# A row-sum kernel over an 8192 x 8192 adjacency: 32 consecutive rows per partition in place of 8

## The chip, the core and the metric

The kernel runs on one core of one Trainium2 chip. Its time is device microseconds, the median of three runs. A core has a matrix engine (TensorE, PE in the profile, with PEld for its weight loads), a vector engine (VectorE, DVE), a scalar engine (ScalarE, ACT), GpSimd (POOL) and a sync engine (SyncE, SP). Sixteen DMA engines move data between HBM and the on-chip memory of 128 partitions.

## What is computed

```
def reference(x, adj, L0_gnn_t):          # x: 8192 x 64, adj: 8192 x 8192, float32
    h = jnp.maximum(_layernorm(x, axis=-1), 0.0)
    Ax = adj @ h
    outer = 0.01 * jnp.sum(h * Ax, axis=1, keepdims=True)
    return x + (1.0 - 0.1 * h - outer)
```

Each row n of the result needs one number, the sum over m of adj[n, m] * (h[n] . h[m]). The kernel never forms adj @ h: it forms the products h[n] . h[m] on TensorE and lets VectorE multiply them with adj and add up along the row. So all 268 MB of adj pass through the core once, and nothing of it is used twice.

## The kernel before

**Tiles.** A row tile is 128 rows of adj, one on each partition, 8192 columns (32 KB) each, 4.19 MB in all. There are 64 (NT). R rows that follow each other in memory belong to one partition, so the rows of tile t on neighbouring partitions lie R rows apart. Before, R = 8: eight blocks of 8 tiles. Neighbouring partitions then start 8 x 32 KB = 256 KB apart in adj.

**Buffers and rounds.** adj_rows holds four row tiles (SLOTS). Four tiles are a round, so there are 16 rounds (NI), two for each block. A round is loaded in three units (UNITS, line 30), of 3, 3 and 2 half tiles: per partition 48, 48 and 32 KB of consecutive bytes. SP issues the loads and waits, before each, until VectorE has used the columns that it overwrites (`halves_used`, semaphore gram_used, one count for each piece). Rounds 1 and 2 have the first half tile of units 0 and 1 asked for on its own, earlier (`load_late`, LATE in line 32). The last rounds are finer: round 13 by whole row tiles (line 180), rounds 14 and 15 by half tiles and, for the last tile, in four loads (line 186).

**A tile's work.** A tile is six pieces of 1536, 1536, 1024, 1536, 1536 and 1024 columns. For a piece TensorE writes the products into one of three buffers of PSUM (`gram_piece`, line 335; two passes, since h is held as a high and a low part), and VectorE multiplies and sums them in one instruction (`sum_columns`, line 282). VectorE waits for a unit by its semaphore (line 290). The early halves have semaphores of their own, for which ScalarE waits before it lays the weights of that tile (`early_half`, line 461).

**ScalarE** picks the 128 rows of h that are the weights of a tile out of hT with three strided copies (`lay_weights`, lines 413 to 417), once the products of the tile before the last one are done, and finishes each tile (`finish`, line 445): it adds up the six partial sums and adds the result to base, which holds x + 1 - 0.1 h.

**The start.** x comes in seven loads (lines 162 and 420), in quarters of 16 tiles. VectorE and ScalarE normalise it quarter by quarter; the last steps (`normalise`, line 249) split h into parts, TensorE transposes groups of four tiles (`transpose`, line 339), and ScalarE writes each group into hT (`take_hT`, line 406), whose columns stand in the order of the rows of adj. With R = 8 a block's 1024 columns are complete after two groups. The products of piece 0 (columns 0 to 1535) are placed after eight groups in TensorE's order, and wait until four have been taken to hT (line 356).

**The end.** out is stored in four DMAs: tiles 0 to 55 in one DMA after all loads have been issued (line 191, when tile 55 is finished), tiles 56 to 61 (line 193), and the last two one by one from ScalarE's queue (line 454).

Of the kernel before, what the change touches and what calls it, by code (L numbers as in the profile page):

```python
# [5 lines left out]
def gnn_layer(nc: bass.Bass, x: bass.AP, adj: bass.AP, out: bass.AP):  # L6
# [3 lines left out]
    fp32 = mybir.dt.float32  # L10
# [9 lines left out]
    P = 128  # L20
    N, D = x.shape
    R = 8
# [9 lines left out]
    LATE = [(i, n) for i in (1, 2) for n in (0, 1)]  # L32
    MR = NI - 3
# [15 lines left out]
    QB = NB // NQ  # L49
    QT = QB * R  # L50
# [15 lines left out]
    adj_v = adj.rearrange("(b p r) c -> b p (r c)", p=P, r=R)  # L66

    ctx = ExitStack()
    with ctx:
# [9 lines left out]
        base = sb("base", [P, NB, R * D], fp32)  # L79
# [11 lines left out]
        outer = sb("outer", [P, R], fp32)  # L91
# [6 lines left out]
        def bank(n):  # L98
            b = BANKS - TB + n % TB
            return gram[:, b * BANK:(b + 1) * BANK]  # L100

# [33 lines left out]
        def _(sp):  # L135
            def load(b, i, n, first=0):

                begin, halves = UNITS[n]
                c, end = (begin + first) * HC, (begin + halves) * HC
                sp.dma_start(adj_rows[:, c:end],  # L140
                             adj_v[b, :, i * SLOTS * N + c:i * SLOTS * N + end]).then_inc(unit_loaded[n], 16)
# [5 lines left out]
            def load_late(b, i, n):  # L147
                begin, halves = UNITS[n]
                halves_used(b, i, begin + 1)
                c = begin * HC  # L150
                sp.dma_start(adj_rows[:, c:c + HC],
                             adj_v[b, :, i * SLOTS * N + c:i * SLOTS * N + c + HC]).then_inc(early_loaded[b * RB + i, n], 16)
                halves_used(b, i, begin + halves)
                load(b, i, n, 1)

            def load_round(b, i):
                for n, (begin, halves) in enumerate(UNITS):
                    halves_used(b, i, begin + halves)
                    load(b, i, n)
# [7 lines left out]
            for b, i in ((0, 1), (1, 0)):  # L167
                load_late(b, i, 0)
                load_late(b, i, 1)
                halves_used(b, i, 2 * SLOTS)  # L170
                load(b, i, 2)
            load_round(1, 1)
            with sp.Fori(2, NB - 2) as b:
                for i in range(RB):
                    load_round(b, i)
            load_round(NB - 2, 0)

            for k in range(SLOTS):
                halves_used(NB - 2, 1, 2 * k + 2)
                sp.dma_start(adj_rows[:, k * N:(k + 1) * N],  # L180
                             adj_v[NB - 2, :, (SLOTS + k) * N:(SLOTS + k + 1) * N]).then_inc(row_loaded[k], 16)
            for r in range(R):
                k = r % SLOTS
                halves_used(NB - 1, r // SLOTS, 2 * k + 2)
                for j, (c, w) in enumerate(TAIL_LOADS[r]):
                    sp.dma_start(adj_rows[:, k * N + c:k * N + c + w],
                                 adj_v[NB - 1, :, r * N + c:r * N + c + w]).then_inc(piece_loaded[k][j], 16)
# [327 lines left out]
```

## Time and profile before

| | us |
|---|---|
| three runs, median | 640.08 |
| lowest and highest | 639.33, 640.75 |
| the profiled execution, its own time | 640.86 |
| its span, first to last instruction | 639.0 |

VectorE is busy for 606.8 us of the span (95%), TensorE for 555.6 (87%), ScalarE for 141.1 (22%), GpSimd for 14.5 (2%). The DMA engines moved 272.68 MB at 427 GB/s in the mean and are busy in nearly every slice. The mean granted clock of TensorE is 0.984. A line of the timeline gives start, duration, engine, line, operation and tiles, and in brackets how long the engine sat idle before it and what released it. A line on DMA issues gives how many there were in a stretch, their size and the median time from issue to landing.

### The profile page before, as it was taken

Reading aid. Unit: us, or ns where it says so; the run is one execution under the profiler, and the core shown is the slowest. Engines: PE = TensorE matmul, PEld = TensorE weight load, DVE = VectorE, ACT = ScalarE, POOL = GpSimd, SP = SyncE. Lnnn points to the kernel's source line nnn. Section 1 sums busy time; section 2 is a strip of 40 time slices with the busy share of each in tenths; the row PEclk is TensorE's granted clock in tenths of the full one; section 3 lists DMA queues with packets and bytes.
Section 4 is the critical chain, followed back from the end, with each engine's and each line's share of the span. In section 5 each row is a group of like instructions: output and inputs, shape, how many; then the busy total and the mean of one; then the engine's idle time right before and its main releaser. Section 6 shows DMA issues by size and latency. Waiting matters only on the chain.

```text
span 639.0 us, 7220 instructions
## 1 busy us (share of the span) xinstructions
PE 555.6 (87%) x2112; PEld 380.4 (60%) x2112; DVE 606.8 (95%) x810; ACT 141.1 (22%) x409; POOL 14.5 (2%) x14
## 2 busy tenths in 40 slices
PE   0689999999988899888998888889888899999996
PEld 0566666666655566565666656566555666666664
DVE  7989999999999899898998989899898999999998
ACT  3442212221221122121221221221211221222121
POOL 0070000000000000000000000000000000000000
PEclk9799999999999999999998999989999999999999
DMA  9999999999999999999999999999999999999998
GB/s 371 443 409 406 438 443 429 437 431 416 449 434 419 443 420 433 447 437 425 434 438 425 438 437 426 437 418 441 437 429 431 420 441 439 415 426 428 432 425 324
DMA packets 11845, 272.68 MB, mean 427 GB/s; under 512 B 1472, under 2 KB 1600, under 8 KB 3776
## 3 DMA queue, kind: packets, MB, share of 16 engines
q1 hardware_dynamic: 11120, 271.78, 99.1%
q10 hardware_dynamic: 720, 0.85, 0.4%
q14 instruction: 4, 0.03, 0.0%
q8 instruction: 1, 0.02, 0.0%
HBM read 270.53 MB, written 2.10 MB: 427 GB/s over the span
## 4 chain that ended last, share of the span: by engine, by line
PE 39%; DMA 36%; DVE 17%; issue 6%; DVEq 1%; ACT 0%; SPq 0%
PE gram L335 38%; DMA adj_rows<-adj 36%; DVE adj_rows L282 14%; PE gram L347 1%; DVE total L228 1%; DVEq L282 1%; DVE h L229 1%; DVE squares L234 1%; DMA base<-x 1%; DVE h L251 0%; ACT hT L411 0%; DVE hilo L261 0%; DVEq L291 0%; DVE hilo L260 0%; SPq L140 0%
## 5 line engine op out<-in xcount | busy, mean ns | idle before, releaser
L282 DVE SCALAR_TENSOR_TENSOR adj_rows<-adj_rows,gram 128x1536 f32<-128x1536 f32 (+1 forms) x384 | 577.2, 1573 | 24.5 <-PE gram L335 14.4
L335 PE MATMUL gram<-hT,weights 128*128 128x512 f32 x2048 | 544.7, 410 | 56.1 <-DVE adj_rows L282 53.1
L335 PEld LDWEIGHTS gram<-hT,weights 128*128 128x128 f32 x2048 | 370.6, 190 | 229.0 <-DVE adj_rows L282 157.5
L415 ACT CAST weights<-hT 128x128 fp32r (+1 forms) x64 | 27.5, 430 | 344.6 <-PE gram L335 330.7
L447 ACT ACTIVATE unread<-partial 128x6 f32 (+1 forms) x63 | 13.1, 208 | 113.2 <-DVE adj_rows L282 113.1
L282 DVE DVE_READ_ACCUMULATOR adj_rows<-adj_rows,gram (+1 forms) x384 | 32.1, 83 | 0.0
L347 PE MATMUL gram<-ident,hilo 128*128 128x128 f32 x64 | 11.8, 350 | 22.0 <-DVE hilo L261 21.4
L417 ACT CAST weights<-hT 64x128 fp32r (+1 forms) x64 | 28.4, 444 | 0.7
L416 ACT CAST weights<-hT 64x128 fp32r (+1 forms) x64 | 28.4, 444 | 0.7
L347 PEld LDWEIGHTS gram<-ident,hilo 128*128 128x128 f32 x64 | 9.8, 182 | 24.0 <-issue 19.0
L451 ACT ACTIVATE base<-base,outer (+1 forms) x63 | 22.0, 349 | 7.2
L447 ACT ACTIVATION_READ_ACCUMULATOR unread<-partial 128x1 f32 x63 | 11.7, 186 | 0.0
L411 ACT CAST hT<-gram 128x512 fp32r<-128x512 f32 x16 | 8.9, 587 | 11.0 <-PE gram L347 11.0
L209 POOL TENSOR_TENSOR base<-base,h 128x1024 f32<-128x1024 f32 x4 | 9.6, 2398 | 0.3
L228 DVE TENSOR_REDUCE total<-base 128x16 f32<-128x1024 f32 x4 | 4.9, 1214 | 3.2 <-DMA base<-x 3.2
L261 DVE TENSOR_TENSOR hilo<-h,hilo 128x512 f32<-128x512 f32 x8 | 5.5, 692 | 0.3
L398 ACT ACTIVATE gram<-h 128x1024 f32<-128x1024 f32 x4 | 4.1, 1027 | 7.1 <-DVE h L229 7.1
L229 DVE SCALAR_TENSOR_TENSOR h<-total,base 128x1024 f32<-128x1024 f32 x4 | 4.9, 1225 | 0.1
L205 POOL TENSOR_SCALAR h<-h 128x1024 f32<-128x1024 f32 x4 | 4.2, 1051 | 33.8 <-DVE hilo L261 33.6
L251 DVE SCALAR_TENSOR_TENSOR h<-h,newton 128x1024 f32<-128x1024 f32 x4 | 4.9, 1222 | 0.1
L234 DVE TENSOR_REDUCE squares<-gram 128x16 f32<-128x1024 f32 x4 | 4.8, 1221 | 0.0
L260 DVE TENSOR_SCALAR hilo<-h 128x512 int32<-128x512 int32 x8 | 3.4, 424 | 1.0 <-PE gram L347 0.9
(19 smaller groups left out, 6.2 us busy)
## 6 DMA issues: line engine op xcount, KB each, us to landing
adj_rows<-adj SPq DMA_DIRECT2D x22, 6144.0 KB, 24.8
adj_rows<-adj SPq DMA_DIRECT2D x21, 4096.0 KB, 25.1
adj_rows<-adj SPq DMA_DIRECT2D x18, 2048.0 KB, 25.4
out<-base SPq DMA_DIRECT2D x1, 1792.0 KB, 31.1
adj_rows<-adj SPq DMA_DIRECT2D x1, 1536.0 KB, 26.2
adj_rows<-adj SPq DMA_DIRECT2D x1, 1280.0 KB, 28.9
base<-x SPq DMA_DIRECT2D x3, 256.0 KB, 3.9
base<-x ACTq DMA_DIRECT2D x3, 256.0 KB, 4.2
```

What stands on the lines that cost most here:

```text
L209: nc.gpsimd.tensor_tensor(b_q, b_q, h[:, q, :, :], ALU.add).then_inc(base_ready, 1)
L228: chain(nc.vector.reduce_sum(total[:, q, :], x_q, AX.X))
L229: nc.vector.scalar_tensor_tensor(out=h[:, q, :, :], in0=over_features(total[:, q, :]), scalar=1.0 / D, in1=x_q, op0=ALU.mult, op1=ALU.subt ...
L234: nc.vector.reduce_sum(squares[:, q, :], sq(q), AX.X).then_inc(squares_summed, 1)
L282: return nc.vector.scalar_tensor_tensor(out=a, in0=a, scalar=-R_CONST, in1=products, op0=ALU.mult, op1=ALU.mult, accum_out=accum)
L335: ins = nc.tensor.matmul(out_j, weights[:, k % 2, s, :], hT[:, c + j:c + j + BANK], start=(s == 0), stop=(s == 1))
L347: ins = nc.tensor.transpose(bank(n)[:, r * P:(r + 1) * P], rows, ident[:, :])
L415: nc.scalar.copy(weights[:, r % 2, 0, :], rows[:, b, r, :])
L416: nc.scalar.copy(weights[0:D, r % 2, 1, :], rows[D:2 * D, b, r, :])
L417: nc.scalar.copy(weights[D:2 * D, r % 2, 1, :], rows[0:D, b, r, :]).then_inc(weights_ready, 1)
L447: nc.scalar.activation(unread[:, 0:NP], partial[:, b * R + r, :], ACT.Copy, accum_out=outer[:, r:r + 1]).then_inc(outer_ready, 1)
L451: nc.scalar.activation(y, y, ACT.Identity, bias=outer[:, r:r + 1]).then_inc(out_ready, 1)
```

## The change

R becomes 32: two blocks (NB = 2) of 32 tiles, so eight rounds (RB) lie in a block and neighbouring partitions start 1 MB apart in adj. The bytes and the columns of each unit stay as they are. With that:

- x comes in five loads: quarter 0 in two halves of 2 KB per partition, as before, the other three quarters in one load each, 4 KB per partition. SP issues three of them (four before) and ScalarE two (three before).
- out is stored by block: tiles 0 to 31 in one DMA of 8 KB per partition, tiles 32 to 61 in one of 7.5 KB, both on SP's queue behind all loads; the second waits for tile 61. The last two tiles go as before.
- hT: a block is 4096 columns and complete only after eight groups, so piece 0 waits until eight groups have been taken (four before); piece 1 (up to column 3071) needs no wait of its own. `take_hT` writes runs of four values 128 bytes apart (32 before), and `lay_weights` reads values 128 bytes apart (32 before).
- early parts: in round 1 unit 0 asks for two half tiles early (one before), unit 1 for one as before; in round 2 unit 0 asks for two (one before) and unit 1 for none (one before).
- round 12 is loaded by whole row tiles, as round 13 was and is.

```diff
-    R = 8
+    R = 32
...
-    LATE = [(i, n) for i in (1, 2) for n in (0, 1)]
-    MR = NI - 3
+    LATE = {(1, 0): 2, (1, 1): 1, (2, 0): 2}
+    WR = 2
+    MR = NI - 2 - WR
...
-            def load_late(b, i, n):
+            def load_late(b, i, n, early):
                 begin, halves = UNITS[n]
-                halves_used(b, i, begin + 1)
...
+                halves_used(b, i, begin + early)
+                c, end = begin * HC, (begin + early) * HC
+                sp.dma_start(adj_rows[:, c:end], adj_v[b, i, :, c:end]).then_inc(early_loaded[b * RB + i, n], 16)
                 halves_used(b, i, begin + halves)
-                load(b, i, n, 1)
...
+                load(b, i, n, early)
...
-            for q in range(NQ):
-                end = q * QB + 1 if q < NQ - 1 else NB
-                sp.dma_start(base[:, q * QB:end, :], x_v[:, q * QB:end, :]).then_inc(x_loaded[q], 16)
...
+            for q, first, end in ((0, 0, QT // 2), (1, QT, 2 * QT), (NQ - 1, (NQ - 1) * QT, NT)):
...
-            sp.wait_ge(out_ready, NT - R)
-            sp.dma_start(out_v[:, 0:NB - 1, :], base[:, 0:NB - 1, :]).then_inc(stored, 16)
-            sp.wait_ge(out_ready, NT - 2)
-            sp.dma_start(out_v[:, NB - 1, 0:(R - 2) * D], base[:, NB - 1, 0:(R - 2) * D]).then_inc(stored, 16)
+            for b in range(NB):
+                end = R if b < NB - 1 else R - 2
+                sp.wait_ge(out_ready, b * R + end)
+                sp.dma_start(out_v[:, b, 0:end * D], of_tiles(b * R, b * R + end)).then_inc(stored, 16)
...
             pe.wait_ge(weights_ready, 1)
-            pe.wait_ge(hT_ready, UQ)
+            pe.wait_ge(hT_ready, R // 4)
             gram_piece(0, 0)
             for n in range(2 * UQ, 3 * UQ):
                 transpose(n)
-            pe.wait_ge(hT_ready, 2 * UQ)
             gram_piece(0, 1)
```

SP's queue at the start, from the loads of round 0 to the last load of round 3 before it enters its loop. A shape is partitions x columns; 4096 columns are a half tile. Before:

```order
L140 DMA adj_rows<-adj 128x12288 x2
L140 DMA adj_rows<-adj 128x8192
L151 DMA adj_rows<-adj 128x4096 [waits gram_used]
L140 DMA adj_rows<-adj 128x8192 [waits gram_used]
L151 DMA adj_rows<-adj 128x4096 [waits gram_used]
L140 DMA adj_rows<-adj 128x8192 [waits gram_used] x2
L151 DMA adj_rows<-adj 128x4096 [waits gram_used]
L140 DMA adj_rows<-adj 128x8192 [waits gram_used]
L151 DMA adj_rows<-adj 128x4096 [waits gram_used]
L140 DMA adj_rows<-adj 128x8192 [waits gram_used] x2
```

The same place now:

```order
L143 DMA adj_rows<-adj 128x12288 x2
L143 DMA adj_rows<-adj 128x8192
L153 DMA adj_rows<-adj 128x8192 [waits gram_used]
L143 DMA adj_rows<-adj 128x4096 [waits gram_used]
L153 DMA adj_rows<-adj 128x4096 [waits gram_used]
L143 DMA adj_rows<-adj 128x8192 [waits gram_used] x2
L153 DMA adj_rows<-adj 128x8192 [waits gram_used]
L143 DMA adj_rows<-adj 128x4096 [waits gram_used]
L143 DMA adj_rows<-adj 128x12288 [waits gram_used]
L143 DMA adj_rows<-adj 128x8192 [waits gram_used]
```

The first request for round 1 was for half a tile and is now for a whole one, and the half tile comes second; in round 2 the early half of unit 1 is gone.

TensorE at the first two pieces of products, with the transposes ahead of them and between them (L347 and L352 are transposes, L335 and L340 products). Before:

```order
L347 MATMUL gram<-ident,hilo 128x128 [waits hT_ready]
L347 MATMUL gram<-ident,hilo 128x128 x3
L335 MATMUL gram<-hT,weights 128x512 [waits hT_ready,weights_ready,squares_summed]
L335 MATMUL gram<-hT,weights 128x512 x5
L347 MATMUL gram<-ident,hilo 128x128 [waits hT_ready,split]
L347 MATMUL gram<-ident,hilo 128x128 x3
L347 MATMUL gram<-ident,hilo 128x128 [waits hT_ready]
L347 MATMUL gram<-ident,hilo 128x128 x3
L347 MATMUL gram<-ident,hilo 128x128 [waits hT_ready,split]
L347 MATMUL gram<-ident,hilo 128x128 x3
L347 MATMUL gram<-ident,hilo 128x128 [waits hT_ready]
L347 MATMUL gram<-ident,hilo 128x128 x3
```

The same place now:

```order
L352 MATMUL gram<-ident,hilo 128x128 [waits hT_ready]
L352 MATMUL gram<-ident,hilo 128x128 x3
L340 MATMUL gram<-hT,weights 128x512 [waits hT_ready,weights_ready,squares_summed]
L340 MATMUL gram<-hT,weights 128x512 x5
L352 MATMUL gram<-ident,hilo 128x128 [waits hT_ready,split]
L352 MATMUL gram<-ident,hilo 128x128 x3
L352 MATMUL gram<-ident,hilo 128x128 [waits hT_ready]
L352 MATMUL gram<-ident,hilo 128x128 x3
L352 MATMUL gram<-ident,hilo 128x128 [waits hT_ready,split]
L352 MATMUL gram<-ident,hilo 128x128 x3
L352 MATMUL gram<-ident,hilo 128x128 [waits hT_ready]
L352 MATMUL gram<-ident,hilo 128x128 x3
```

Nothing moves in TensorE's order. What differs is the count for which the first product waits: four groups in hT before, all eight transposed so far now.

## Rows read from the trace of the kernel before

**Rows 1.** The page, busy time of the engines, and the slices of 16 us

```profile
PE 555.6 (87%) x2112; PEld 380.4 (60%) x2112; DVE 606.8 (95%) x810; ACT 141.1 (22%) x409; POOL 14.5 (2%) x14
...
GB/s 371 443 409 406 438 443 429 437 431 416 449 434 419 443 420 433 447 437 425 434 438 425 438 437 426 437 418 441 437 429 431 420 441 439 415 426 428 432 425 324
```

**Rows 2.** Chain that ended last, in order of time: start us, us, what

```profile
28.99 2.52 PE gram L335 x6
...
33.78 1.40 PE gram L335 x6
...
195.24 24.80 DMA adj_rows<-adj
...
466.56 24.93 DMA adj_rows<-adj
...
592.06 31.12 DMA adj_rows<-adj
...
636.80 0.22 DVE base L326
```

**Rows 3.** Timeline of DVE: the first piece of tile 16

```profile
181.51 1.75 DVE L282 SCALAR_TENSOR_TENSOR adj_rows<-adj_rows,gram 128x1536 f32<-128x1536 f32 x1 [1.31 <-DMA adj_rows<-adj]
```

**Rows 4.** The stretches: us, busy of each engine, PEclk, DMA share, GB/s

```profile
28.00:32.00 4.00, 4.00 (x17) 3.32 (x16) 3.66 (x6) 1.19 (x3) 0.00 (x0) 0.58 0.96 418
...
40.00:60.00 20.00, 19.20 (x77) 13.58 (x76) 19.86 (x27) 3.96 (x12) 9.11 (x5) 1.00 1.00 414
...
340.00:380.00 40.00, 35.71 (x137) 24.82 (x136) 37.49 (x53) 7.81 (x24) 0.00 (x0) 0.98 1.01 434
...
520.00:560.00 40.00, 37.59 (x144) 25.29 (x143) 40.00 (x53) 8.51 (x27) 0.00 (x0) 1.00 0.99 425
```

**Rows 5.** Timeline of PE at the start of the products

```profile
25.16 3.82 PE L347 MATMUL gram<-ident,hilo 128*128 128x128 f32 x16 [4.21 <-DVE hilo L261]
28.64 2.87 PE L335 MATMUL gram<-hT,weights 128*128 128x512 f32 x6
31.34 1.04 PE L347 MATMUL gram<-ident,hilo 128*128 128x128 f32 x8
```

**Rows 6.** Timeline of ACT: the eighth group taken, weights of tile 1

```profile
29.02 0.59 ACT L411 CAST hT<-gram 128x512 fp32r<-128x512 f32 x1 [0.27 <-PE gram L347]
...
39.05 0.46 ACT L417 CAST weights<-hT 64x128 fp32r<-64x128 f32 x1
```

**Rows 7.** Timeline of DVE: last splits, pieces 0 and 2 of tile 0, tile 1

```profile
32.49 0.43 DVE L260 TENSOR_SCALAR hilo<-h 128x512 int32<-128x512 int32 x1 [0.73 <-PE gram L347]
...
34.89 1.75 DVE L282 SCALAR_TENSOR_TENSOR adj_rows<-adj_rows,gram 128x1536 f32<-128x1536 f32 x1
...
39.51 1.22 DVE L282 SCALAR_TENSOR_TENSOR adj_rows<-adj_rows,gram 128x1024 f32<-128x1024 f32 x1 [1.19 <-PE gram L335]
...
42.55 0.08 DVE L282 DVE_READ_ACCUMULATOR adj_rows<-adj_rows,gram  x1
...
45.37 1.75 DVE L282 SCALAR_TENSOR_TENSOR adj_rows<-adj_rows,gram 128x1536 f32<-128x1536 f32 x1
```

**Rows 8.** Timeline of SP: start us, us, issues

```profile
2.61 1.43 SPq L140 DMA_DIRECT2D adj_rows<-adj  x3
40.77 0.33 SPq L151 DMA_DIRECT2D adj_rows<-adj  x1
49.97 0.33 SPq L140 DMA_DIRECT2D adj_rows<-adj  x1
54.47 0.33 SPq L151 DMA_DIRECT2D adj_rows<-adj  x1
...
619.53 8.29 SPq L193 DMA_DIRECT2D out<-base  x1
```

**Rows 9.** DMA issues of five stretches, from 3.5, 40, 49, 88 and 0 us: KB, us to landing

```profile
adj_rows<-adj SPq DMA_DIRECT2D x1, 4096.0 KB, 44.7
...
adj_rows<-adj SPq DMA_DIRECT2D x1, 2048.0 KB, 12.4
...
adj_rows<-adj SPq DMA_DIRECT2D x1, 4096.0 KB, 14.8
...
adj_rows<-adj SPq DMA_DIRECT2D x1, 2048.0 KB, 18.1
...
base<-x SPq DMA_DIRECT2D x1, 256.0 KB, 3.0
```

**Rows 10.** DMA issues of three stretches, from 1.7, 602.45 and 630 us: KB, us to landing

```profile
base<-x SPq DMA_DIRECT2D x1, 512.0 KB, 7.4
...
out<-base SPq DMA_DIRECT2D x1, 1792.0 KB, 31.1
...
out<-base ACTq DMA_DIRECT2D x1, 32.0 KB, 1.5
```

**Rows 11.** Timeline of DVE at the end: first piece after the last wait

```profile
623.02 0.08 DVE L282 DVE_READ_ACCUMULATOR adj_rows<-adj_rows,gram 128x1 f32 x1
623.20 1.75 DVE L282 SCALAR_TENSOR_TENSOR adj_rows<-adj_rows,gram 128x1536 f32<-128x1536 f32 x1
```

**Rows 12.** The waits in total: us, times, longest

```profile
ACT weights L415 <- PE gram L335: 330.7, 60, 8.4
```

More of the change, by code:

```diff
@@ L48, in gnn_layer @@
     NQ = 4
-    QB = NB // NQ
-    QT = QB * R
+    QT = NT // NQ
     NU = NT // 4
@@ L100, in bank, with of_tiles @@
             return gram[:, b * BANK:(b + 1) * BANK]
+        def of_tiles(first, end):
+            return base[:, first * D:end * D]
         x_loaded = [sem(f"x_loaded{q}") for q in range(NQ)]
@@ L165, in _, with load_unit @@
+            def load_unit(b, i, n):
+                begin, halves = UNITS[n]
+                halves_used(b, i, begin + halves)
+                load(b, i, n)
+            for q, first, end in ((0, 0, QT // 2), (1, QT, 2 * QT), (NQ - 1, (NQ - 1) * QT, NT)):
+                b = first // R
+                sp.dma_start(of_tiles(first, end),
+                             x_v[:, b, (first - b * R) * D:(end - b * R) * D]).then_inc(x_loaded[q], 16)
             for n in range(len(UNITS)):
                 load(0, 0, n)
[L167 to L187, printed above, removed]
@@ L190, in _ @@
-            sp.wait_ge(out_ready, NT - R)
-            sp.dma_start(out_v[:, 0:NB - 1, :], base[:, 0:NB - 1, :]).then_inc(stored, 16)
-            sp.wait_ge(out_ready, NT - 2)
-            sp.dma_start(out_v[:, NB - 1, 0:(R - 2) * D], base[:, NB - 1, 0:(R - 2) * D]).then_inc(stored, 16)
+            for g in range(1, 4):
+                for n in range(len(UNITS)):
+                    if (g, n) in LATE:
+                        load_late(g // RB, g % RB, n, LATE[g, n])
+                    else:
+                        load_unit(g // RB, g % RB, n)
@@ new lines, in _ @@
+            for b, first, end in ((0, 4, RB), (1, 0, MR - RB)):
+                with sp.Fori(first, end) as i:
+                    for n in range(len(UNITS)):
+                        load_unit(b, i, n)
+            for g in range(MR, MR + WR):
+                b, i = g // RB, g % RB
+                for k in range(SLOTS):
+                    halves_used(b, i, 2 * k + 2)
+                    c, end = k * N, (k + 1) * N
+                    sp.dma_start(adj_rows[:, c:end], adj_v[b, i, :, c:end]).then_inc(row_loaded[k], 16)
@@ new lines, in _ @@
+            for t in range(len(TAIL)):
+                i, k = RB - len(TAIL) // SLOTS + t // SLOTS, t % SLOTS
+                halves_used(NB - 1, i, 2 * k + 2)
+                for j, (c, w) in enumerate(TAIL_LOADS[t]):
+                    c, end = k * N + c, k * N + c + w
+                    sp.dma_start(adj_rows[:, c:end], adj_v[NB - 1, i, :, c:end]).then_inc(piece_loaded[k][j], 16)
+            for b in range(NB):
+                end = R if b < NB - 1 else R - 2
+                sp.wait_ge(out_ready, b * R + end)
+                sp.dma_start(out_v[:, b, 0:end * D], of_tiles(b * R, b * R + end)).then_inc(stored, 16)
@@ L411, in take_hT, with lay_weights @@
                 nc.scalar.copy(dst, src).then_inc(hT_ready, 1)
[L413 to L421 removed]
+            def lay_weights(b, i, k):
+                rows = hT[:, :].rearrange("k (b p i r) -> k b i r p", r=SLOTS, i=RB, p=P)
+                nc.scalar.copy(weights[:, k % 2, 0, :], rows[:, b, i, k, :])
+                nc.scalar.copy(weights[0:D, k % 2, 1, :], rows[D:2 * D, b, i, k, :])
+                nc.scalar.copy(weights[D:2 * D, k % 2, 1, :], rows[0:D, b, i, k, :]).then_inc(weights_ready, 1)
+            for q, first, end in ((0, QT // 2, QT), (2, 2 * QT, 3 * QT)):
+                b = first // R
+                act.dma_start(of_tiles(first, end),
+                              x_v[:, b, (first - b * R) * D:(end - b * R) * D]).then_inc(x_loaded[q], 16)
             act.wait_ge(eps_ready, 1)
```

117 lines of the change are left out of this document (50 added, 67 removed).

## The prediction, made before the changed kernel was run

> **What bounds the kernel now.** I read the busy times first: VectorE works for 606.8 us of 639.0 and the DMA engines in every slice, so two resources lie within a few per cent of each other [rows 1]. Busy shares can't say which of them sets the end, so I went to the chain in order of time. In its middle stand long pieces "DMA adj_rows<-adj", one in each round of four tiles: the first lands at 195.24 + 24.80 = 220.04 us, the one seven rounds later at 466.56 + 24.93 = 491.49 [rows 2]. That is 38.78 us for a round of 16.78 MB, 433 GB/s, or 9.69 us a tile. VectorE needs less: tile 1 starts at 45.37 and tile 16 would start at 180.2, fifteen tiles later, had it not waited 1.31 us for its data until 181.51 [rows 3, 7]: 8.98 us a tile. So from 181 us on VectorE waits for data, about 3 us a round, and the stream of adj sets the pace.
>
> The end is set the same way, though it doesn't look so. After 507 us VectorE hardly waits. But its last wait, 0.1 us before 623.20, is for a load that was issued at 592.06 and landed at 623.18 [rows 2, 11]: the second half of tile 62. Behind it lie one half tile and one tile, 4.49 + 8.98 = 13.5 us, and 623.20 + 13.5 is 636.7, where the last addition stands (636.80). The rule for every term below is therefore: what delays the arrival of tile 62's second half delays the end one for one, and what only helps VectorE gives nothing. VectorE trails the last load by 3.8 us, and that is its minimum with these last loads, since one half tile and one tile after that wait are 13.5 us of work, against one tile, 9.7 us, still to arrive.
>
> **How much the stream has lost.** At 491.49 us 49.5 tiles have landed. At 9.69 us each they would take 480 us, and the 2.1 MB of x another 4.9, from the first bytes at about 2 us: 487. So some 5 us are lost, all of it before 181 us, since by the same sum the 17.5 tiles of 181.5 would have been there at 176.5. Two places are seen. First, x: its last load is issued at about 2.1 us and lands 7.4 us later, at 9.5 [rows 10]; at 433 GB/s it would have been done some 1.2 us sooner, allowing 1.5 us for the completion, which is what the last 32 KB store takes in all [rows 10]. Second, the first refill. The four tiles of round 0 have landed at 3.6 (the third of three issues from 2.61) + 44.7 = 48.3 us, the first early half at 40.77 + 12.4 = 53.2 (4.9 us later, as the rate wants it), but the next whole tile, asked for at 49.97, at 64.8 [rows 8, 9]. That is 11.6 us for a tile that needs 9.7: a hole of 1.9 us. The stretch from 40 to 60 us shows it as 414 GB/s against 434 later [rows 4].
>
> **Start of the products: +0.6 us.** The first product stood at about 28.98 us, right behind the transposes (25.16 + 3.82) [rows 5]. Now it waits until the eighth group is in hT, which ends at 29.02 + 0.59 = 29.61 [rows 6]. TensorE's order is fixed, so the 0.63 us reach all the later transposes. VectorE already waits for these (0.73 us at 32.49, 1.19 us for piece 2 at 39.51) [rows 7], so nothing swallows the delay: tile 0 ends at 46.0 instead of 45.37. Bounds: 0.3, if TensorE's clock rises at the same time as before and part of the piece that ran at 420 ns a matmul then runs at 233 [rows 2]; and 1.9, if the pause holds the clock down. At the lower level sixteen transposes took 3.82 us, at the higher eight take 1.04 [rows 5], so every eight that stay slow cost 0.9. I take 0.6, the pause itself.
>
> **The refill in new portions: +0.35 us.** The first request now waits for the whole of tile 0 and asks for a whole tile. VectorE is done with it at 45.4 + 0.6 = 46.0. What does a request cost when the queue is about to run dry? The row for it is the one at 49.97: 14.8 us, less its own 9.7, is 5.1. The new one lands at 46.0 + 5.1 + 9.7 = 60.8, and the half tile behind it, asked for at 50.6, at 65.7. The same 5.5 tiles had landed at 64.8. That is +0.9 with the 0.6 of the start in it, so +0.3 to +0.35 of its own. Bounds: the nearest cheaper row is the first x load, landed 3.0 us after its issue with at least 0.6 us of transfer in it [rows 9], so 2.4 of delay; then the tile lands at max(48.3, 46.0 + 2.4) + 9.7 = 58.1 and the half at 63.0, 1.8 us before 64.8. The upper bound is a second hole like the first, +1.9. The later requests have room: asked at about 55, 64 and 73 us, when what is queued goes on landing until 66, 70 and 80. The lost early half of unit 1 in round 2 comes at 90 us, where a load already took 18.1 us from issue to landing [rows 9], and costs nothing.
>
> **x in 4 KB packets: 0.** It may give back half of the 1.2 us, and SP issues one load fewer (0.4 us). But it only brings forward the landing of round 0, from 48.3 to perhaps 47.5, and the refill behind it hangs on VectorE's 46.0 and not on that. Quarter 0 comes as before, so VectorE starts as before; quarter 1, as one load, may come 0.3 us late, or not. If the refill has no hole, the gain is kept: bounds -1.0 and +0.3.
>
> **Round 12 in whole row tiles: +0.3 us.** It takes 2 to 3 us of waiting from VectorE, but the end hangs on the load of tile 62, so this is worth 0 by the rule above; it is cover only for a stream that comes earlier. Its price is the rate: when whole rows are in flight, from 520 to 560 us, the stretch shows 425 GB/s against 434 [rows 4]. On three tiles' worth (the last unit was one already) 2% is 0.6 us. By landings it is less: 13.5 tiles from 491.49 to 623.18 took 131.7 us, 0.9 more than at 9.69, so 0.2 for three. I take 0.3, with bounds 0 and 0.6.
>
> **Stores, weights, copies: 0.** out is the same 2.1 MB, behind all loads on SP's queue both times; the 1792 KB issued at 602.5 landed at 633.6 [rows 10], and the block of tiles 32 to 61, now asked for at 619.5 [rows 8] behind the same queue, ends where the old one did, 1.5 us ahead of the last store. Were that cover gone, up to 1 us of the last store would show. The strided copies of ScalarE hide in its 330.7 us of waiting for TensorE [rows 12]. At the start the weights of tile 1 are ready at 39.5 [rows 6] and wanted at about 42.6, when the third piece's successor has freed a buffer [rows 7], so they may take three times their 0.45 us. The early waits of ScalarE block only the weights of a tile that is a tile away.
>
> The sum is 0.6 + 0.35 + 0.3 = +1.25 us, on 640.86 of the profiled execution 642.1, and on the median of 640.08, which lies 0.8 lower, **641.3 us**.
>
> **Rival 1, the hole closes (637.9).** The old portions, a half tile and then a whole one 9.2 us later, may have been the very cause of the hole: a half tile is 4.9 us of stream. A whole tile asked for 2.3 us ahead of the end of round 0 may suffice. Then the 5.5 tiles land at 63.0 or, with x's gain, at 62.4, which is 2.4 us earlier; round 12 by rows lets VectorE follow; +0.3 for the rows leaves -2.1. It decides at a delay of 2.3 us from request to stream. For it speaks the x row (2.4), against it the row at 49.97, of equal size and 15 us away in time.
>
> **Rival 2, partitions 1 MB apart slow the stream (652, slower).** The sixteen engines read at the same time from addresses that are apart by multiples of 256 KB, and by 1 MB afterwards. No row shows a slower pitch; against it speaks that the stream holds 433 GB/s with power-of-two distances now, round after round. The price by rows: if the rate of all rounds fell as it does in the stretch with whole rows, 425 for 434, 2%, the 560 us of stream after 60 us would grow by 11 us; at the 414 of the worst stretch by 27. It decides when a round takes over 38.9 us, since the lower limit is VectorE's 35.9. The Trainium skill, in "DMA: Bandwidth & Descriptors", section "Latency and other measured facts", says that copies between HBM tensors of 16 KiB rows fall with the pitch, from 214 GB/s in full to 207 at 512 KiB and 164 at 2 MiB. Half way between these, taken for reads alone, would be an estimate of 13% on the stream, 75 us. By that page the change would be a large loss; those are copies that read and write HBM, and its chance is part of this rival's.
>
> **Rival 3, the clock (642.6, slower).** TensorE's granted clock is 0.58 of full speed in the mean of 28 to 32 us, so at its lower level for most of it [rows 4]. If the 0.6 us pause keeps it there for one product and eight transposes more, the start costs 1.9 instead of 0.6.
>
> **Rival 4, nothing reaches the end (640.1).** Early delays may be filled again: if the hole is not where the stream loses, the later start is swallowed by the 2 us of queue.
>
> **How the numbers follow.** Forecast 0.38, rival 1 0.28, rival 2 0.10, rival 3 0.12, rival 4 0.12. A measurement of this kernel can tell about 0.2%, 1.3 us, from no change; the forecast of +1.25 stands just at that line, so it gives 0.24 to "same" and 0.14 to "slower". With rival 1 (0.24 faster, 0.04 same), rival 2 (slower), rival 3 (0.10 slower, 0.02 same) and rival 4 (0.10 same, 0.02 faster) this makes 0.26 faster, 0.40 same, 0.34 slower. The range has to reach rival 1 with its bound of -1.0 for x below, and rival 3 with the upper bounds of the refill and the rows above: 637.0 to 645.0. It leaves out rival 2 and little else.
>
> **What would show it.** Right: the first product of piece 0 at about 29.7 us; tile 0's end at 46.0; first refill issued then and landed at 60 to 61 us; rounds in the middle 38.8 us apart; VectorE without waits in round 12 but with several small ones in rounds 14 and 15, the last 13.5 us before the end. Wrong: a first refill that lands at 58 (rival 1); rounds over 39 us apart or fewer GB/s in every slice (rival 2); transposes of over 200 ns after 32 us (rival 3); strided copies far above 0.45 us, which I have at nothing.

## The result, and the profile after: 1% slower

The changed kernel takes 647.12 us (median of five, 644.63 to 647.26) against 640.08: a ratio of 1.0098, with a 95% interval of 1.0087 to 1.0108. The forecast was 641.3, the range ended at 645.0. The profiled execution is one of the fastest of the five, 644.63 us with a span of 642.9, so the profile first shows the smaller part of the loss, 3.8 us. The slices of the page that answer to [rows 1]:

```profile
GB/s 338 425 418 395 438 436 427 426 416 431 448 428 426 434 419 444 432 434 425 434 441 422 442 425 426 440 424 439 434 425 430 431 434 432 420 431 427 425 427 314
```

Of the first four slices, three are well below those of before (371 443 409 406) and one is above; their sum is 53 lower, and 53 x 16 us at 430 GB/s are 2.0 us of stream. The later slices go up and down by 10 to 20 GB/s in either kernel, so they can't be compared one by one. The chain in order of time, as in [rows 2]:

```profile
197.97 24.79 DMA adj_rows<-adj
...
431.23 24.38 DMA adj_rows<-adj
...
594.24 32.80 DMA adj_rows<-adj
```

The load that landed at 220.04 lands at 222.76, 2.7 us later; tile 62's second half at 627.04, 3.9 us later. In the middle a round takes what it took (from 222.76 to 455.61 are six, 38.8 us each). The last waits of VectorE have the form that was foretold, a few small ones and then 13.5 us of work, which answers to [rows 11]:

```profile
617.27 1.75 DVE L286 SCALAR_TENSOR_TENSOR adj_rows<-adj_rows,gram 128x1536 f32<-128x1536 f32 x1 [0.97 <-DMA adj_rows<-adj]
622.17 1.75 DVE L286 SCALAR_TENSOR_TENSOR adj_rows<-adj_rows,gram 128x1536 f32<-128x1536 f32 x1 [0.32 <-DMA adj_rows<-adj]
627.07 1.75 DVE L286 SCALAR_TENSOR_TENSOR adj_rows<-adj_rows,gram 128x1536 f32<-128x1536 f32 x1 [0.32 <-DMA adj_rows<-adj]
```

So the end still hangs on the stream, and most of what the stream lost, 2.7 of 3.9 us, is lost before 223 us. The timeline there, DVE, PE and SP, answers to [rows 5, 7, 8]:

```profile
5.21 1.22 DVE L232 TENSOR_REDUCE total<-base 128x16 f32<-128x1024 f32 x1 [4.33 <-DMA base<-x]
...
30.91 1.61 PE L340 MATMUL gram<-hT,weights 128*128 128x512 f32 x6 [0.77 <-ACT hT L416]
...
35.89 1.75 DVE L286 SCALAR_TENSOR_TENSOR adj_rows<-adj_rows,gram 128x1536 f32<-128x1536 f32 x1
...
46.48 0.33 SPq L153 DMA_DIRECT2D adj_rows<-adj  x1
```

VectorE begins on x at 5.21 instead of 4.06: the first quarter of x itself is late. The first product waits 0.77 us, but then takes 1.6 us instead of 2.9. The first request stands at 46.48, when tile 0 ends (46.0 was foretold). The landing of the last unit of round 0, and that of the first request (the issues from 3.5 and 40 us on, as in [rows 9]):

```profile
adj_rows<-adj SPq DMA_DIRECT2D x1, 4096.0 KB, 46.7
...
adj_rows<-adj SPq DMA_DIRECT2D x1, 4096.0 KB, 13.7
```

Round 0 has landed at 50.4, not 48.3, and the refill follows 9.8 us later, at 60.2, without a hole. So the hole of 1.9 us that the kernel before had there is gone, and most of the 2.1 us by which round 0 is late is given back: 5.5 tiles have landed at 65.4 instead of 64.8. The stretches:

```profile
10.00:30.00 20.00, 7.47 (x32) 6.12 (x32) 19.41 (x29) 8.77 (x15) 0.00 (x0) 1.00 0.97 393
60.00:140.00 80.00, 75.16 (x286) 50.57 (x285) 80.00 (x107) 17.39 (x54) 0.00 (x0) 1.00 1.01 428
140.00:220.00 80.00, 72.62 (x273) 49.54 (x272) 76.60 (x103) 16.67 (x51) 0.00 (x0) 0.98 1.00 432
220.00:610.00 390.00, 348.73 (x1310) 238.34 (x1310) 369.31 (x491) 78.70 (x246) 0.00 (x0) 0.98 1.00 431
```

The same stretches of before:

```profile
10.00:30.00 20.00, 8.63 (x35) 7.32 (x36) 19.35 (x31) 8.37 (x15) 0.00 (x0) 0.86 1.00 433
60.00:140.00 80.00, 75.28 (x286) 50.55 (x285) 80.00 (x109) 17.69 (x54) 0.00 (x0) 1.00 1.01 435
140.00:220.00 80.00, 73.14 (x278) 49.12 (x276) 76.31 (x102) 17.64 (x54) 0.00 (x0) 1.00 1.00 432
220.00:610.00 390.00, 348.63 (x1309) 238.11 (x1309) 370.61 (x493) 80.27 (x245) 0.00 (x0) 0.98 1.00 431
```

Two losses are seen here: 40 GB/s over 20 us (1.9 us of stream) and 7 over 80 us (1.3 us). From 140 us on the rates agree to 1 GB/s, which over 480 us can still hide 1.1 us.

From 10 to 30 us nothing but round 0 is in flight, all asked for by 4.2 us. The engines are busy (0.97) and move 9% less: packets that take longer, not a missing request.

### The profile page after: what moved, and what is told of

Read it like the earlier page. It is cut to its first block, busy times and chain, and to the rows that moved or that the text cites. A ratio compares the mean times of both kernels' runs of the same rounds, so it can differ in the third digit from the quotient of the medians.

```text
span 642.9 us, 7247 instructions
## 1 busy us (share of the span) xinstructions
PE 555.4 (86%) x2112; PEld 380.8 (59%) x2112; DVE 607.1 (94%) x810; ACT 138.5 (22%) x409; POOL 14.5 (2%) x14
## 4 chain that ended last, share of the span: by engine, by line
PE 43%; DMA 36%; DVE 12%; issue 7%; DVEq 1%; ACT 0%; SPq 0%
PE gram L340 42%; DMA adj_rows<-adj 36%; DVE adj_rows L286 9%; PE gram L352 1%; DVEq L286 1%; DVE total L232 1%; DMA base<-x 1%; DVE h L233 1%; DVE squares L238 1%; ACT hT L416 0%; DVE h L255 0%; DVE hilo L265 0%; DVEq L295 0%; DVE hilo L264 0%; SPq L143 0%
## 5 line engine op out<-in xcount | busy, mean ns | idle before, releaser
L340 PE MATMUL gram<-hT,weights 128*128 128x512 f32 x2048 | 544.1, 409 | 59.1 <-DVE adj_rows L286 55.2
L340 PEld LDWEIGHTS gram<-hT,weights 128*128 128x128 f32 x2048 | 371.1, 190 | 231.5 <-DVE adj_rows L286 158.4
L352 PE MATMUL gram<-ident,hilo 128*128 128x128 f32 x64 | 11.8, 350 | 23.2 <-DVE hilo L265 22.5
L423 ACT CAST weights<-hT 64x128 fp32r (+1 forms) x64 | 27.5, 429 | 0.7
L422 ACT CAST weights<-hT 64x128 fp32r (+1 forms) x64 | 27.3, 427 | 0.7
L352 PEld LDWEIGHTS gram<-ident,hilo 128*128 128x128 f32 x64 | 9.7, 180 | 25.0 <-issue 19.9
```

Source lines behind the costliest of these rows:

```text
L340: ins = nc.tensor.matmul(out_j, weights[:, k % 2, s, :], hT[:, c + j:c + j + BANK], start=(s == 0), stop=(s == 1))
L352: ins = nc.tensor.transpose(bank(n)[:, r * P:(r + 1) * P], rows, ident[:, :])
L422: nc.scalar.copy(weights[0:D, k % 2, 1, :], rows[D:2 * D, b, i, k, :])
L423: nc.scalar.copy(weights[D:2 * D, k % 2, 1, :], rows[0:D, b, i, k, :]).then_inc(weights_ready, 1)
```

## The experiments

Each median stands against the kernel before on the same chip, measured beside it (639.7 to 639.9 us). From one chip to another the changed kernel itself differs: 647.12 us above, 645.53 in e12. Where a text below names theories A to H, the expectation printed with the run says what each is.

### First group: the distance, or the rest

**e1**: the kernel before with adj's rows 1 MB apart.

```diff
-    adj_v = adj.rearrange("(b p r) c -> b p (r c)", p=P, r=R)
+    adj_v = adj.rearrange("(b p i k) c -> b i p (k c)", p=P, i=8, k=SLOTS)
...
-            with sp.Fori(2, NB - 2) as b:
+            for b in range(2, NB - 2):
```

> The kernel before with one thing changed: the loads of adj take rows that lie 1 MB apart between neighbouring partitions, 256 KB before (so the rows are not those of the tile, and the numbers of the output are not the reference's); x, out, requests, packet sizes as before. Theory A (the distance of 1 MB makes the DMA engines collide while they run in step, at the start and after an irregular request): 644 to 647 us, unit 0 of round 0 landed at 25 us or later instead of 24.1, packets of 48 KB slower than in the middle until about 30 us, and no loss in the middle (38.8 us a round). Theory B (the late start: x in longer pieces and the later first product): 640.1 us, as before. Theory C (the new requests and row tiles): 640.1 us.

642.65 us, 1.0047 (1.0034 to 1.0060). The distance alone costs 2.9 us, less than theory A's 4 to 7, and theories B and C are not enough. The early stretches are slow as in the changed kernel:

```profile
10.00:30.00 20.00, 8.41 (x38) 7.12 (x39) 19.39 (x30) 8.57 (x16) 0.00 (x0) 0.91 0.96 386
60.00:140.00 80.00, 75.45 (x287) 50.78 (x286) 80.00 (x107) 17.11 (x53) 0.00 (x0) 1.00 1.01 430
```

But here too the hole at the refill takes up part of it. The whole tile asked for at 48.79 us took this long (the issue from 48.5 us on):

```profile
adj_rows<-adj SPq DMA_DIRECT2D x1, 4096.0 KB, 15.7
```

So 5.5 tiles have landed at 64.5, 0.3 us before the 64.8 of the kernel before. Against e7 below, a profile of the old distance whose hole was smaller (63.4), it is 1.1 us late. Where the rest of the 2.9 us goes is taken up in the next section.

**e2**: the changed kernel with 256 KB again, all else new.

```diff
-    adj_v = adj.rearrange("(b p i k) c -> b i p (k c)", p=P, i=RB, k=SLOTS)
+    adj_w = adj.rearrange("(b p i k) c -> b i p (k c)", p=P, i=2, k=SLOTS)
```

> The changed kernel with one thing undone: the loads of adj take rows 256 KB apart between partitions (not those of the tile, so the output's numbers are not the reference's). Theory A: the loss goes, 640 to 641.5 us, unit 0 of round 0 landed by 24.2 us, first products still late by about 1 us. Theory B: 645 to 647 us, as the changed kernel. Theory C: 645 to 647 us.

643.35 us, 1.0051 (1.0038 to 1.0064): 3.5 us of loss without the distance, so the distance is at most half the story. (Here, as in e1, SP's loops over the rounds are written out.) From 10 to 30 us it moves 433 GB/s again. But there is a new hole:

```profile
10.00:30.00 20.00, 7.16 (x31) 6.07 (x32) 19.42 (x29) 8.54 (x15) 0.00 (x0) 1.00 1.00 433
44.00:52.00 8.00, 7.73 (x32) 5.41 (x31) 8.00 (x11) 1.95 (x6) 7.67 (x5) 1.00 0.63 245
```

The DMA engines are idle for over a third of 8 us. Here the first product took 2.90 us, not 1.61, and the first request for round 1 came at 48.35 us:

```profile
31.23 2.90 PE L344 MATMUL gram<-hT,weights 128*128 128x512 f32 x6 [0.77 <-ACT hT L420]
...
48.35 0.33 SPq L157 DMA_DIRECT2D adj_rows<-adj  x1
```

**e3**: x in loads of 8 tiles.

```diff
-            for q, first, end in ((0, 0, QT // 2), (1, QT, 2 * QT), (NQ - 1, (NQ - 1) * QT, NT)):
+            for q, first, end in ((0, 0, QT // 2), (1, QT, 3 * QT // 2), (2, 2 * QT, 5 * QT // 2),
+                                  (3, 3 * QT, 7 * QT // 2), (3, 7 * QT // 2, NT)):
```

> The changed kernel with x in loads of 8 tiles (2 KB per partition) in the order of before, still 8 KB apart. If longer pieces behind the first load hold it up, the first sum over x starts at 4.1 us instead of 5.2, and tile 0 ends at 45.3 instead of 46.4; if it is the distance of x's rows, it stays at 5.2. Theory A: the end hardly moves, 644 to 647 us. Theory B: the end comes 1 us sooner than that of the changed kernel.

646.25 us, 1.0094 (1.0081 to 1.0108), and the first sum at 4.77 us. So of x's 1.15 us about 0.4 may come from the long pieces behind the first load and 0.7 from somewhere else (one profile of this kernel; the nine others with x's pieces 8 KB apart stand at 5.10 to 5.61). The end does not measurably move. Its profile also has the slow first product, 2.90 us, and the first request at 47.73.

**e4**: the changed kernel with the requests and row tiles of before.

```diff
-    LATE = {(1, 0): 2, (1, 1): 1, (2, 0): 2}
-    WR = 2
+    LATE = {(1, 0): 1, (1, 1): 1, (2, 0): 1, (2, 1): 1}
+    WR = 1
```

> The changed kernel with the requests of before: one half tile early in units 0 and 1 of rounds 1 and 2, and only round 13 by row tiles. Theory A: 644 to 648 us, and where collisions fall may differ. Theory B: no change against the changed kernel. Theory C: 641 to 643 us.

644.18 us, 1.0071 (1.0055 to 1.0087): 2.9 us less than the changed kernel's first median and 1.3 less than that of e12, where the intervals overlap. So what the requests and round 12 are worth here isn't settled, and the parts do not simply add up.

### Second group: each of the other parts alone

**e5**, the requests, and **e6**, round 12 by row tiles, on the kernel before:

```diff
-    LATE = [(i, n) for i in (1, 2) for n in (0, 1)]
+    LATE = {(1, 0): 2, (1, 1): 1, (2, 0): 2}
...
-    MR = NI - 3
+    WR = 2
+    MR = NI - 2 - WR
```

> The kernel before with the new early requests alone (a whole tile first, then a half; no early half of unit 1 in round 2); rows 256 KB apart, x, products and round 12 as before. Theory D (the new requests cost by themselves, above all unit 1 of round 2, which now comes as one request of 48 KB a partition at 102 us; in the run with everything but the distance it landed 1.5 us late): 641.5 to 643.5 us. Theory A2 (the requests cost nothing; what the distance does not explain is x and the late first product): 639.8 us.

> The kernel before with round 12 in whole row tiles alone. All theories: the end hangs on tile 62's second half, so 639.8 us within 0.6; the prediction had +0.3 for it.

e5: 640.08 us, 1.0004 (0.9996 to 1.0013), no cost that can be told from none. e6: 640.79 us, 1.0014 (1.0005 to 1.0023), 0.9 us, three times my term and a little above the bound of 0.6, though its interval (0.3 to 1.5 us) holds both.

**e7**, the later first product, on the kernel before:

```diff
-            pe.wait_ge(hT_ready, UQ)
+            pe.wait_ge(hT_ready, 2 * UQ)
```

> The kernel before with the first product waiting for eight groups in hT instead of four, alone. Theory D: the delay of 0.6 us is swallowed at the refill or by a faster clock for the first product, 639.8 to 640.4 us. Theory A2: +1 us or more, 641 us.

640.35 us, 1.0010 (1.0001 to 1.0019), 0.1 to 1.2 us. The pause of 0.77 us is there, and in the profiled execution the product then took 1.62 us, so VectorE's first piece stood at 34.84, as before.

**e8**, 16 rows for each partition, with the requests and row tiles of before and the first product again behind four groups:

```diff
-    R = 32
+    R = 16
```

> The changed kernel with R = 16: four blocks, rows 512 KB apart, each quarter of x one block of memory that is read in one piece except for quarter 0, first product after four groups, and the requests and row tiles of before. Theory A (collisions grow with the distance): between the run with 256 KB and that with 1 MB, 640 to 642.5 us, unit 0 of round 0 landed between 24.1 and 25.2 us. If only 1 MB collides: 639 to 640.5 us.

640.43 us, 1.0010 (1.0001 to 1.0019); its stretch from 10 to 30 us moves 433 GB/s:

```profile
10.00:30.00 20.00, 8.29 (x36) 7.07 (x37) 19.38 (x30) 8.66 (x16) 0.00 (x0) 1.00 1.00 433
```

At 512 KB the loss of 1 MB is not there.

So no part but the distance costs more than 0.9 us alone (x follows in e15), and e2 has all of them and loses 3.5. What e2 shows and none of them alone does is the hole of 245 GB/s at 44 to 52 us.

### Third group: the clock and the dry queue

**e9** keeps TensorE at work in its wait ahead of the fifth group; **e10** does it on e5, **e11** on e2; **e12** is the changed kernel once more.

```diff
-            for n in range(2 * UQ):
+            for n in range(UQ):
+                transpose(n)
+            for _ in range(16):
+                nc.tensor.transpose(gram[:, 4 * BANK:4 * BANK + P], ident[:, :], ident[:, :])
+            for n in range(UQ, 2 * UQ):
                 transpose(n)
```

> The changed kernel with 16 transposes of the identity added on TensorE, into a bank that nobody reads, in the 4.2 us in which it waits between the fourth and fifth group. Theory E (the changed kernel has two courses: the first product at the higher clock, 1.6 us, and the refill just in time, 644.6 us; or at the lower clock, 2.9 us, then the first request comes at 48 us, after the queue has run dry, 647.2 us): with the clock kept up the first product starts by 30 us and takes 1.6 us, tile 0 ends by 45.5, and no run is near 647; median 642.5 to 644.7 us. Theory F (the two courses have another cause, as where adj lies in memory): the median stays at 646 to 647 us.

> The changed kernel once more, for the second course and beside the three others on one chip. Theory E: times in two groups, near 644.6 and 647.2 us; where the profiled execution is one of the upper group, its first product takes 2.9 us, the first request for round 1 comes at 47.5 us or later, and the stretch from 44 to 52 us is far below 430 GB/s with the DMA engines partly idle. Theory F: an upper profile with the first product at 1.6 us.

e9: 642.92 us, 1.0046 (1.0033 to 1.0059), none of five runs above 643.53. e12 on the same chip: 645.53 us, 1.0078 (1.0058 to 1.0097), six runs from 642.5 to 647.2, spread rather than in two groups as theory E had it. Its profile is of the run of 647.2 us. First the timeline of PE and of SP:

```profile
30.79 2.90 PE L340 MATMUL gram<-hT,weights 128*128 128x512 f32 x6 [0.77 <-ACT hT L416]
...
48.43 0.33 SPq L153 DMA_DIRECT2D adj_rows<-adj  x1
```

And its stretches:

```profile
28.00:32.00 4.00, 3.23 (x12) 2.54 (x12) 3.86 (x7) 1.76 (x3) 0.00 (x0) 0.50 1.08 467
...
44.00:52.00 8.00, 7.73 (x32) 5.42 (x31) 8.00 (x11) 1.95 (x6) 7.67 (x5) 1.00 0.72 261
```

The first product takes 2.90 us, at a granted clock of 0.50, the lower level (1.2 GHz). In the first profile the same stretch had this:

```profile
28.00:32.00 4.00, 3.23 (x15) 2.45 (x14) 3.83 (x8) 1.82 (x4) 0.00 (x0) 1.00 0.99 418
```

The same instructions took 1.61 us there, at a granted clock of 1.00 (2.4 GHz). The row of the granted clock alone doesn't settle it, though: in e2 and e3 the product took 2.90 us with 1.00 in that stretch. What I go by is the time of the instructions. What follows in e12 is 1.9 us of delay on VectorE's first piece (37.84 for 35.89), a first request at 48.43 instead of 46.48, and a queue that has run dry: 261 GB/s with the engines 0.72 busy, and the tile landed 13.1 us after its request, at 61.5. With the clock held up, as the timeline of PE in e9 shows, the product takes 1.62 us:

```profile
29.59 1.62 PE L340 MATMUL gram<-hT,weights 128*128 128x512 f32 x6 [0.82 <-ACT hT L420]
```

The first request then stands at 45.18, and the stretch moves 410 GB/s:

```profile
44.00:52.00 8.00, 7.47 (x30) 5.19 (x30) 8.00 (x12) 1.60 (x6) 5.39 (x3) 1.00 0.99 410
```

> The kernel before with the new requests and the same 16 transposes: the candidate for a kernel faster than both. Theory E: the first whole tile is asked for at 43 us, well ahead of 48.3, no slow stretch behind it, and always the course of the best runs of the requests alone: 638.5 to 639.6 us. Theory F: 640 us, as the requests alone.

639.71 us, 0.9998 (0.9989 to 1.0007), no gain over the kernel before, though in its profile 5.5 tiles have landed 1.9 us sooner (62.9). Nothing tried here beats the kernel before.

> The changed kernel with adj's rows 256 KB apart (not those of the tile, so the output's numbers are not the reference's) and the 16 transposes. Theory E: what was left without the distance, 3.4 us, came from the late first request; with it early, 639.5 to 641 us. Theory F: 642.5 to 643.5 us, as without the transposes.

642.13 us, 1.0037 (1.0023 to 1.0052): theory E, which had 639.5 to 641, falls short. Against e2 the transposes are worth 1.2 us here, with intervals that overlap, where they were worth 2.6 between e12 and e9. Between e9 and e11 the distance is worth only 0.8 us, again with intervals that overlap, and 2.3 us are still unexplained.

### Fourth group: what was left

**e13** is e11 with x read as before, in 2 KB pieces that lie end to end; **e14** is e11 with `(2, 1): 1` put back into LATE; **e15** is the kernel before with the new loads of x; **e16** is e9 with the LATE and WR of e4.

```diff
-    x_v = x.rearrange("(b p r) d -> p b (r d)", p=P, r=R)
+    x_v = x.rearrange("(b p r) d -> p b (r d)", p=P, r=8)
```

> The changed kernel with adj's rows 256 KB apart, the 16 transposes, and x read as before: seven loads, 2 KB pieces that lie end to end in memory (rows of x and adj are not those of the tile, so the output's numbers are not the reference's). Theory G (x's pieces 8 KB apart make the first load 1.2 us late, and that delays the first request): the first sum over x starts at 4.1 us instead of 5.3, tile 0 ends at 44.2, and the time falls from 642.1 to 640.0-640.8 us. Theory H (the rest is the 48 KB request in round 2): 641.5 to 642.3 us.

640.71 us, 1.0015 (1.0006 to 1.0024). The first sum is back at 4.02 us, and the median is 1.4 us lower than that of e11, as theory G had it. But its path is not the one of theory G, which had tile 0 ending at 44.2. The transposes and the first request, in e13:

```profile
25.13 3.70 PE L356 MATMUL gram<-ident,hilo 128*128 128x128 f32 x16 [1.98 <-DVE hilo L269]
...
45.18 0.33 SPq L157 DMA_DIRECT2D adj_rows<-adj  x1
```

and the first request in e11:

```profile
45.34 0.33 SPq L157 DMA_DIRECT2D adj_rows<-adj  x1
```

The earlier x was lost again behind transposes that ran slowly (3.70 us for sixteen; in e11 the first eight of them took 1.09), and the request comes only 0.16 us sooner. Until 99 us the landings of e11 and e13 agree to 0.2 us. They part at the 48 KB request of round 2, issued at 99.24 in e11 and 99.08 in e13, first e11:

```profile
adj_rows<-adj SPq DMA_DIRECT2D x1, 6144.0 KB, 19.8
```

then e13:

```profile
adj_rows<-adj SPq DMA_DIRECT2D x1, 6144.0 KB, 18.9
```

That is where theory H looked, and e13 has this request as e11 has it. So x's pieces lower the median, by an interval that just touches, and the two profiles do not show how.

> The changed kernel with adj's rows 256 KB apart (not those of the tile, so the output's numbers are not the reference's), the 16 transposes, and the early half of unit 1 in round 2 given back. Theory H: the slow stretch after 100 us goes, 11 tiles have landed 0.9 us sooner, 641 us. Theory G: 642.1 us, no change.

641.12 us, 1.0028 (1.0018 to 1.0039): 1.0 us less than e11 in the median, with intervals that overlap, on another chip. The stretches, of e11:

```profile
60.00:140.00 80.00, 75.20 (x286) 50.69 (x285) 80.00 (x109) 17.36 (x54) 0.00 (x0) 1.00 1.01 432
```

and of e14:

```profile
60.00:140.00 80.00, 75.15 (x286) 50.58 (x285) 80.00 (x109) 17.40 (x54) 0.00 (x0) 1.00 1.01 436
```

The direction is that of theory H, but the difference is no proof: e13 and e5, which lack the same half, move 435 and 434 GB/s there, and e15, which has it, 431. So H is left open.

> The kernel before with the new loads of x alone: quarter 0 in 2 KB pieces, the others in 4 KB, all 8 KB apart between partitions (rows of x that are not those of the tile, so the output's numbers are not the reference's). Theory G: the first sum starts at 5.2 us instead of 4.06; the first request comes a microsecond later but is for half a tile and still in time, so 640 to 641 us. Theory H: 639.8 us, and the first sum at 4.1 us.

640.02 us, 1.0006 (0.9997 to 1.0015), with the first sum at 5.44. The late x is real, and costs nothing that can be measured in the kernel before, whose first request is for half a tile and stands here at 41.98.

> The changed kernel with the 16 transposes and the requests and row tiles of before. If the requests cost only through the late start, this equals the changed kernel with the transposes, 642.9 us; if they cost by themselves, 641.5 to 642.2 us. Both theories: above 641 us, because of the 1 MB.

642.40 us, 1.0040 (1.0026 to 1.0053), 0.5 us below e9, with intervals that overlap: once the clock is out of it, the requests and round 12 show no difference that can be told from none.

## Why the prediction was wrong

**The step that failed first: 1 MB between partitions had no term in the sum.** It was left to rival 2, and alone it costs 2.9 us (e1), more than the whole +1.25 that was forecast. The second is the start of the products, whose sum took one course of TensorE where the kernel has two.

**The model of the end held.** The changed kernel ends 13.5 us after the landing of tile 62's second half (627.07 to 640.57), as foretold. In e16 VectorE no longer waits for that load, so there the stream and VectorE set the end together.

**"x in 4 KB packets: 0 ... Quarter 0 comes as before" failed.** Its bounds were -1.0 and +0.3. Quarter 0 has the same size but its pieces lie 8 KB apart and longer ones follow; the first sum stood 1.15 us late. Alone that costs nothing measurable (e15); in the kernel with the new requests the median falls by 1.4 us without it (e11 to e13, whose intervals just touch), by a path that stays open.

**"Start of the products: +0.6" had the pause right and left out what a late start does.** The pause is there (0.77 us). In the first profile the product behind it ran at the higher clock and more than paid for it; in e12 it ran at the lower, and piece 0 of VectorE came at 37.84, 2.95 us after that of before. Of these 2.95 us 1.04 are x's, so the start itself cost 1.9, the upper bound of the forecast. Rival 3 named the clock and priced it at +1.3 us, with a chance of 0.12. Its sign, transposes of over 200 ns after 32 us, is there in e12 (sixteen in 3.24 us). It left out what comes next: a first request at 48.4, just before round 0 has landed (49.3) and too late to keep the queue full. Holding the clock up took 2.6 us off the median on one chip (e12 to e9; here too the intervals just touch), and 1.2 without the distance (e2 to e11).

**"The refill in new portions: +0.35" fitted the profile** (60.8 and 65.7 foretold, 60.2 and 65.4 found) by luck. The forecast had round 0 landed at 48.3 and then a hole of 2.8 us; the run had round 0 at 50.4 and no hole. A request 3.9 us ahead of the last landing is in time (so is that of e5, 4.3 us ahead), and the delay of 5.1 us that the forecast took from one row is too long: where the queue is dry, the tile took 13.1 us (e12) and 12.2 (e2) from its request, 3.4 and 2.5 beyond its own 9.7. The term was also priced at one start, and the kernel's start varies by 2 us. The lost early half of round 2, which I had at nothing, may cost up to 1.0 us in the late kernel (e14); in the kernel before it costs nothing (e5).

**Rival 2 had one cause and the wrong shape.** I gave 1 MB a chance of 0.10 and a price of 11 us, a rate lower in all rounds, and left it out of the sum. The rounds in the middle keep their 38.8 us (38.9 in e1). The distance shows plainly from 10 to 30 us: 386 to 420 GB/s in the seven profiles with 1 MB (420 in e12, 393 in the first profile of the same kernel), 433 to 435 in those of all others. The median of e1 has it at 2.9 us. Not all of this is lost in that stretch, as the landings below show. The Trainium skill, "DMA: Bandwidth & Descriptors", section "Latency and other measured facts", has copies at a pitch of 2 MiB at 164 of 214 GB/s; for loads at 1 MB the runs here agree in direction and are far from it in size, 0.47% of the time instead of the 13% estimated. (A rate 13% lower would make 560 us longer by some 85, not by the 75 that the prediction has.)

**Round 12 by row tiles: +0.3** came out as 0.9 us (e6), with 0.3 at the edge of the interval.

One place in the profiles puts the parts side by side: VectorE's first piece of the same tile, which waits for its load in every kernel, so that its start is where the stream stands (one profile each, with the time of that execution):

```
before  234.79 (640.86)   changed  237.49 (644.63)   again (e12)     239.05 (647.20)
e1      235.25 (642.59)   e9       236.26 (642.40)   e16             235.73 (642.12)
e2      237.30 (644.05)   e11      235.60 (642.11)   e13 234.57 (641.17)  e14 234.50 (641.08)
e5      233.04 (639.25)   e7       233.50 (639.58)   e15             234.66 (640.77)
```

The kernels that differ from before in one part other than the distance stand at 233.0 to 234.7, no later than before. In the changed kernel 2.7 of 3.8 us, in e12 4.3 of 6.3, are lost by this place. From there to the end of the execution it is 406.1 to 406.2 us in before, e5, e7, e9 and e15, 406.5 to 406.8 in e2, e11, e13 and e14 (their execution times exceed the profile's span by 2.1 to 2.2 us, the others' by 1.8 to 1.9, so some 0.3 of it is not in the stream), and 407.1 to 408.2 in e1, the changed kernel and e12. So a smaller loss comes late in three of the seven profiles with 1 MB; e3, e4, e9 and e16, which have it too, stand at 406.1 to 406.4.

The landings say where the rest goes (in us, issue and time to landing added; the last two columns from the chains of the profiles):

| | 5.5 tiles | 11 tiles | 13.5 tiles | load of the wait near 220 us | tile 62's second half |
|---|---|---|---|---|---|
| before | 64.8 | 118.3 | 142.4 | 220.0 | 623.2 |
| e7 | 63.4 | 116.9 | 141.2 | 218.7 | 621.9 |
| e1 | 64.5 | 118.0 | 142.8 | 220.5 | 624.9 |
| changed | 65.4 | 119.1 | 144.8 | 222.8 | 627.0 |
| again (e12) | 66.4 | 121.4 | 146.6 | 224.3 | 629.6 |
| e9 | 65.3 | 118.8 | 143.9 | 221.5 | 624.7 |

Up to 118 us e1 is not behind the profile of before at all, though its stretch from 10 to 30 us is the slowest of all: the hole of before was as long. Against e7, of which e1 is 3.0 us behind in the end, it loses 1.1 us by 5.5 tiles, 0.7 more by 220 us and 1.2 after that. So the slow first stretch is the clearest trace of the distance, but by these two profiles it is a good third of its cost. The changed kernel likewise loses 0.6 us by 5.5 tiles and 2.1 more by 220 us, 1.6 of them between 11 and 13.5 tiles.

By medians the parts are 2.9 us for the distance, 2.6 for the clock, 1.4 for x, 0.9 for round 12 and up to 1.0 for the half: 8.8 against the 7.0 measured. They were taken off in different company and overlap: with the clock held up the distance was worth 0.8 us (e9 and e11), and without the distance the clock 1.2 (e2 and e11). So the split is rough. What is shown is that the distance costs 2.9 us alone, and that the changed kernel loses 2.6 us less when TensorE is kept at work ahead of the first product; how the rest divides is not. Open are: why packets slow down from 10 to 30 us and by how much less in some executions (engines that step together after a common start would fit, but no run here sees them one by one); what the distance does after that; by what path x's pieces act; whether the early half matters; and what decides at which of its speeds the first product runs.

## What to carry to other kernels

A stream that is the bound must be looked at where it starts and where its requests change, not only in its steady rate. A slow stretch is not yet a loss: follow the landings to where the next hole would have been. Price each edit at the latest start that the kernel can show, since a request that comes in time in one execution comes 2 us later, and too late, in the next. Where an edit moves the address distance between partitions, change the view alone, on the old kernel, before anything else; it is a short edit, and it was the only part that cost over 1 us by itself. Parts that cost next to nothing alone (x, the requests, the later product: 0.2 to 0.6 us each) cost 3.5 us together with round 12 (e2), most likely since they eat the same slack.

## What was unexpected of the hardware

DMA engines that report themselves busy can move 9% less: 0.97 busy with 393 GB/s, 1.00 with 433, in the same 20 us of two kernels that ask for the same bytes. A distance of 1 MB between partitions does it, by 3 to 11% in seven profiles; 512 KB did not (e8). And the same first product takes 1.61 us in some executions and 2.90 in others of one kernel. The pause of 0.77 us does not decide it: behind it the product took 1.61 or 1.62 us (changed, e4, e7) and 2.90 (e2, e3, e12), without it 1.62 (e1, e5) and 2.87 (before).
